# Experts' norm moved into the row copies, tile tables built in pieces, and 14 of 16 images combined between tiles

**Profile.** How to read it: one execution, slowest core, us unless ns; L and a number is a source line. 1 busy time by engine, 2 the same in 40 slices (tenths; PEclk the granted TensorE clock), 3 DMA queues, 4 the chain that set the end, 5 groups by cost and what they waited for, 6 DMA issues and landing times.

```text
span 1170.0 us, 26843 instructions
## 1 busy us (share of the span) xinstructions
PE 1042.0 (89%) x6730; PEld 906.9 (78%) x6731; DVE 650.4 (56%) x2561; ACT 723.3 (62%) x2142; POOL 662.8 (57%) x612
## 2 busy tenths in 40 slices
PE   4778998889999888998769899999999999999990
PEld 2746777777777776777648889999999999999990
DVE  5336787878878787877745622222222222227765
ACT  1256777677677777767545455555555555558883
POOL 0012267776876677786646556666665555555551
PEclk8579999999999999999958899999999999999995
DMA  7001012211222121111021222322222222256755
GB/s 296 5 32 37 37 65 65 69 50 48 73 73 64 61 71 55 47 49 36 31 61 42 64 72 82 119 80 79 79 82 73 72 71 71 69 175 234 276 199 226
DMA packets 50441, 102.05 MB, mean 87 GB/s; under 512 B 12461, under 2 KB 30903, under 8 KB 50129
## 3 DMA queue, kind: packets, MB, share of 16 engines
q1 hardware_dynamic: 31104, 58.93, 16.0%
q0 software_dynamic: 16832, 34.12, 8.4%
q10 hardware_dynamic: 2448, 8.39, 1.8%
HBM read 57.70 MB, written 44.60 MB: 87 GB/s over the span
## 4 chain that ended last, share of the span: by engine, by line
PE 69%; DVE 13%; issue 6%; ACT 4%; POOL 2%; DVEq 1%; DMA 0%; POOLq 0%; ACTq 0%; SPq 0%
PE psum L444 65%; ACT arena L756 4%; PE psum L447 4%; DVE arena L1166 2%; POOL slots_dram L1589 1%; DVE arena L1195 1%; DVE arena L1126 1%; POOL arena L1550 1%; DVE arena L1523 1%; DVE arena L1171 1%; DVE t_all L1230 1%; DVE mi L1280 1%; DVE arena L1514 0%; DVE arena L1139 0%; DVE arena L1275 0%
## 5 line engine op out<-in xcount | busy, mean ns | idle before, releaser
L756 ACT ACTIVATE arena<-psum 128x128 f32<-128x128 f32 (+4 forms) x647 | 272.8, 455 | 348.2 <-PE psum L447 230.8
L444 PE MATMUL psum<-arena 128*128 128x256 f32 (+3 forms) x2104 | 417.6, 337 | 19.4 <-DVE arena L1140 8.5
L1632 POOL DMA_INDIRECT y_dram<-arena x270 | 272.2, 1008 | 198.6 <-issue 112.7
L444 PEld LDWEIGHTS psum<-arena 128*128 128x128 f32 x2104 | 338.5, 197 | 54.7 <-issue 12.4
L1589 POOL DMA_INDIRECT slots_dram<-xn,pos x256 | 259.3, 1013 | 78.6 <-issue 78.6
L444 PEld LDWEIGHTS psum<-w_all,arena 128*128 128x128 f32 x2160 | 263.4, 193 | 7.4 <-issue 0.4
L444 PE MATMUL psum<-w_all,arena 128*128 x2160 | 264.0, 276 | 0.0
L756 ACT ACTIVATE arena<-psum,arena 128x256 f32<-128x256 f32 x540 | 235.3, 474 | 12.3 <-PE psum L444 8.1
L1475 DVE TENSOR_TENSOR arena<-psum,b_all 128x256 f32<-128x256 f32 x135 | 57.3, 425 | 254.3 <-PE psum L444 252.9
L1550 POOL TENSOR_TENSOR arena<-arena,m_half 128x1 f32<-128x1 f32 (+2 forms) x48 | 94.6, 1971 | 139.2 <-DVE arena L1114 104.4
L444 PE MATMUL psum<-wkc,arena 128*128 128x256 f32 (+1 forms) x512 | 115.0, 360 | 0.0
(11 more groups left out here) (167 smaller groups left out, 1000.8 us busy)
## 6 DMA issues: line engine op xcount, KB each, us to landing
arena<-slots_dram SPq DMA_DIRECT2D x135, 132.0 KB, 2.1
arena<-y_dram SPq DMA_DIRECT2D x30, 512.0 KB, 4.5
arena<-in_x SPq DMA_DIRECT2D x16, 512.0 KB, 4.0
t_all<-in_xt SPq DMA_DIRECT2D x16, 512.0 KB
out_dram<-arena ACTq DMA_DIRECT2D x15, 512.0 KB, 3.8
y_dram<-arena POOLq DMA_INDIRECT x270, 2.3
w_all<-in_w SPq DMA_DIRECT2D x2, 2048.0 KB, 13.2
slots_dram<-xn,pos POOLq DMA_INDIRECT x256
```

The costliest lines, as they stand in the source:

```text
L444: return nc.tensor.matmul(o, lhsT, rhs, start=start, stop=stop)
L756: return nc.scalar.activation(o, i, f, **kw)
L1632: g.indirect_dma_start(y_dram, bass.IndirectOffsetOnAxis(ap=XS[q][:, j, P:P + 1].bitcast(U32), axis=0), YS[q][:, j, :], None, bounds_check ...
```

**Starting point.**

- median of 3 runs: 1172.12 us (1169.77 to 1176.71)
- the profiled execution: time, span: 1171.79 us, 1170.0 us
- busy share PE, PEld, DVE, ACT, POOL: 89%, 78%, 56%, 62%, 57%
- chain that ended last: PE 69%, DVE 13%, issue 6%, ACT 4%
- window 620 to 1020 us: busy PE, ACT, DVE: 395.2, 224.0, 122.7 us
- window 1060 to 1100 us: busy PE, ACT, DVE: 40.0, 34.7, 28.1 us
- window 1145 to 1170 us: busy PE, ACT, DVE: 0.0, 9.8, 14.0 us

**Reference program.**

```python
x = x + _L0_conv_ref(_gn(x), wq, wk, wv)          # first block: linear attention
t = _to_tokens(x)
t = t + _L1_attn_ref(_ln_t(t), ...)               # second block
t = t + _L1_ffn_ref(_ln_t(t), ...)                # experts

def _L1_ffn_ref(x, Wr, br, ln_g, ln_b, W1, b1, W2, b2):   # D 128, E 8, H 512
    logits = xt @ Wr + br
    top_p, top_idx = jax.lax.top_k(softmax(logits), 2)
    weights = top_p / top_p.sum(axis=-1, keepdims=True)
    xn = (xt - mu) * jax.lax.rsqrt(var + LN_EPS)
    xe = xn[None, :, :] * ln_g[:, None, :] + ln_b[:, None, :]
    h = gelu(einsum('end,edh->enh', xe, W1) + b1[:, None, :])
    y = einsum('enh,ehd->end', h, W2) + b2[:, None, :]
    out = (weights[:, :, None] * take(y, top_idx)).sum(axis=1)
```

**Change tried.**

- Gain and shift are no longer folded into W1 and b1: the 32 products of TensorE, the eight scalings of ScalarE and the addition to b1 go away. A table `affine` holds per expert the four columns of b1, gain and shift. VectorE copies the six columns of a tile's expert into one of four buffers (`affine_of`, three tiles ahead, with a register load of its own), and ScalarE applies gain and shift in the copy that `rows_in` makes anyway.
- The early table is made in two pieces (`find_early` before turn 16, `place_early` before turn 17), and what only the late table needs is counted behind tile 6 (`count_early`). The late table is made in five more pieces behind tiles 8 to 12, before in two behind tiles 6 and 7.
- The late tiles are sorted in three classes: rows full after 12 images, after 14, and the rest. So 14 images are combined between tiles, from tile 107 to the last, and images 14 and 15 come behind it, loaded and stored in halves.

```diff
+AFF = CHUNKS + 2
+AFF_RING = 4
...
-MIX_FROM = SEEN * TILES + EXPERTS + 5
+MIXED = 14
+MIX_FROM = FFN_TILES - 2 * MIXED
+CLASSES = 3
...
 WEIGHTS = [("w0", 3 * P), ("wqkv", 3 * P), ("wvT", P), ("wout", P), ("bv", 1), ("bqkv_row", 3 * P),
-           ("bout_row", P), ("wr", EXPERTS), ("br_row", EXPERTS), ("ln_gT", EXPERTS), ("ln_bT", EXPERTS),
-           ("b1", EXPERTS * CHUNKS)]
+           ("bout_row", P), ("wr", EXPERTS), ("br_row", EXPERTS), ("affine", EXPERTS * AFF)]
...
-            first = (MIX_FROM // RING + 1) * RING
-            for q in range(RING):
-                sp.wait_ge(y_done[q], 16 * SUB * (SEEN + 1 - (q == RING - 1)))
-            load_y(0)
-            load_y(1)
-            for t in range(first, FFN_TILES):
+            for t in range(MIX_FROM // RING * RING, FFN_TILES):
                 load_slots(at(t))
-                n = (t - first) // 2 + 2
-                if (t - first) % 2 and n < SEEN:
+                n = (t - MIX_FROM - 3) // 2
+                if n == 0 and (t - MIX_FROM) % 2:
+                    for q in range(RING):
+                        sp.wait_ge(y_done[q], 16 * SUB * (SEEN + 1 - (q == RING - 1)))
+                if 0 <= n < MIXED and (t - MIX_FROM) % 2:
                     load_y(n)
+            load_y(MIXED - 1)
             for q in range(RING):
                 sp.wait_ge(y_done[q], 16 * SUB * len(range(q, FFN_TILES, RING)))
-            for n in range(SEEN, IMAGES - 1):
-                load_y(n)
-            q, r = buffer_of(IMAGES - 1)
-            sp.wait_ge(o_ready, 2 * (q + HELD * (r - 1) + 1))
-            for half in range(2):
-                part = slice(half * HALF, (half + 1) * HALF)
-                for buf, first, landed in ((Y1, 0, late_in[half]), (Y2, TOKENS, late_in[2 + half])):
-                    rows = y_dram[first + (IMAGES - 1) * POS:first + IMAGES * POS].rearrange("(p t) c -> p t c", p=P)
+            for k in range(4):
+                n, half = MIXED + k // 2, k % 2
+                q, part = buffer_of(n)[0], slice(half * HALF, (half + 1) * HALF)
+                for buf, first, landed in ((Y1, 0, late1_in[k]), (Y2, TOKENS, late2_in[k])):
+                    rows = y_dram[first + n * POS:first + (n + 1) * POS].rearrange("(p t) c -> p t c", p=P)
                     sp.dma_start(buf[q][:, part, :], rows[:, part, :]).then_inc(landed, 16)
...
-            def before(i):
-                if i == 3:
-                    pe.wait_ge(b1_ready, 1)
-                if i == 1:
-                    pe.wait_ge(ffn_in, 48)
-                    for e in range(EXPERTS):
-                        for c in range(CHUNKS):
-                            k = e * CHUNKS + c
-                            last = mm(PC[:, k:k + 1], w1_all[:, e, c * P:(c + 1) * P], W["ln_bT"][:, e:e + 1])
-                    last.then_inc(lnb_psum, 1)
-            turns(pe, turn_body, IMAGES + 1, before)
...
+            pe.wait_ge(ffn_in, 48)
...
-            def before(i):
-                if i == 2:
-                    act.wait_ge(lnb_psum, 1)
-                    for e in range(EXPERTS):
-                        last = act_of(w1_all[:, e, :], w1_all[:, e, :], ACT.Copy, scale=W["ln_gT"][:, e:e + 1])
-                    last.then_inc(w1_scaled, 1)
-            turns(act, turn_body, IMAGES + 3, before)
...
-                act_of(XT[q % 2], PX, ACT.Copy).then_inc(xt_ready, 1)
+                act.wait_ge(affine_ready, t + 1)
+                affine = AFC[q % AFF_RING]
+                act_of(XT[q % 2], PX, ACT.Identity, bias=affine[:, CHUNKS + 1:AFF], scale=affine[:, CHUNKS:CHUNKS + 1]
+                       ).then_inc(xt_ready, 1)
...
-                act.wait_ge(w1_ready, t + 1)
                 for c in range(CHUNKS):
                     act.wait_ge(h_psum, CHUNKS * t + c + 1)
-                    act_of(H[p][:, c, :], PH[c], ACT.Gelu, bias=B1C[p][:, c:c + 1]).then_inc(h_ready, 1)
+                    act_of(H[p][:, c, :], PH[c], ACT.Gelu, bias=AFC[q % AFF_RING][:, c:c + 1]).then_inc(h_ready, 1)
...
+            def store_late(n, half):
+                q, r = buffer_of(n)
+                act.wait_ge(o_ready, 2 * n + 1 + half)
...
                 k = t - MIX_FROM
-                if 0 <= k < 2 * SEEN:
+                if 0 <= k < 2 * MIXED:
                     weigh_first(k // 2, k % 2)
-                if 2 < k < 2 * SEEN and k % 2 == 1:
+                if 2 < k < 2 * MIXED and k % 2 == 1:
                     store((k - 3) // 2)
-            store(SEEN - 1)
...
-            for half in range(2):
-                weigh_first(SEEN, half)
-            for n in range(SEEN, IMAGES):
-                for half in range(2):
-                    if n + 1 < IMAGES:
-                        weigh_first(n + 1, half)
-                if n < IMAGES - 1:
-                    store(n)
-            for half in range(2):
-                store_late(half)
+            store(MIXED - 1)
+            weigh_first(MIXED, 0)
+            weigh_first(MIXED, 1)
+            store_late(MIXED, 0)
+            weigh_first(MIXED + 1, 0)
+            store_late(MIXED, 1)
+            weigh_first(MIXED + 1, 1)
+            store_late(MIXED + 1, 0)
+            store_late(MIXED + 1, 1)
...
-            def early_tiles():
...
+            def find_early():
                 add_up(cum[:, :], fits[:, :])
-                chain(v.tensor_tensor(behind[:, :, :], bc(number, EXPERTS, 2), bc(cum[:, :], EARLY, 1), ALU.is_ge))
-                v.tensor_reduce(e_at, behind[:, :, :], AX.X, ALU.add)
+                chain(v.tensor_tensor(behind[:, :, :], bc(C["tile_no"], EXPERTS, 2), bc(cum[:, :], EARLY, 1), ALU.is_ge))
+                chain(v.tensor_reduce(e_of[:, :], behind[:, :, :], AX.X, ALU.add))
+            def place_early():
...
                 chain(v.tensor_tensor(mine[:, :, :], behind[:, :, :], bc(fits[:, :], EARLY, 1), ALU.mult))
                 chain(v.tensor_reduce(skip, mine[:, :, :], AX.X, ALU.add))
...
-                chain(v.tensor_tensor(behind[:, :, :], bc(C["iota16"][:, 0:EXPERTS], EARLY, 1), bc(e_at, EXPERTS, 2),
-                                      ALU.is_equal))
-                chain(v.tensor_reduce(start[:, 0:EXPERTS], behind[:, :, :].rearrange("p i e -> p e i"), AX.X, ALU.add))
-                v.tensor_tensor(avail[:, 0:EXPERTS], start[:, EXPERTS:2 * EXPERTS], start[:, 0:EXPERTS], ALU.subtract)
                 dv.drain().then_inc(tab_ready, 1)
-            def find_late():
-                e_at, skip, number = e_of[:, 0:LATE], skip_of[:, 0:LATE], C["tile_no"][:, 0:LATE]
+            def count_early():
+                taken = late_behind.rearrange("p i e -> p (i e)")[:, 0:EARLY * EXPERTS]
...
+                chain(v.tensor_tensor(taken, bc(C["iota24"][:, 0:EXPERTS], EARLY, 1), bc(e_of[:, :], EXPERTS, 2), ALU.is_equal))
+                chain(v.tensor_reduce(start[:, 0:EXPERTS], taken.rearrange("p i e -> p e i"), AX.X, ALU.add))
+                chain(v.tensor_tensor(avail[:, 0:EXPERTS], start[:, EXPERTS:2 * EXPERTS], start[:, 0:EXPERTS],
+                                      ALU.subtract))
+            def count_late():
                 rows_of_experts()
                 count_tiles(0.498, fits[:, :])
-                chain(v.tensor_tensor(avail[:, EXPERTS:2 * EXPERTS], fits[:, :], start[:, EXPERTS:2 * EXPERTS],
...
-                add_up(cum2[:, 0:EXPERTS], avail[:, 0:EXPERTS])
...
+                for k in range(CLASSES):
+                    a, b = k * EXPERTS, (k + 1) * EXPERTS
+                    add_up(cum2[:, a:b], avail[:, a:b])
+                    if k:
+                        chain(v.tensor_scalar(cum2[:, a:b], cum2[:, a:b], cum2[:, a - 1:a], None, ALU.add))
+            def find_late():
+                number = C["tile_no"][:, 0:LATE]
+                chain(v.tensor_tensor(late_behind[:, :, :], bc(number, CLASSES * EXPERTS, 2), bc(cum2[:, :], LATE, 1), ALU.is_ge))
+                chain(v.tensor_reduce(e_of[:, 0:LATE], late_behind[:, :, :], AX.X, ALU.add))
...
                 chain(v.tensor_tensor(late_mine[:, :, :], late_behind[:, :, :], bc(avail[:, :], LATE, 1), ALU.mult))
...
+                chain(v.tensor_reduce(skip_of[:, 0:LATE], late_mine[:, :, :], AX.X, ALU.add))
+                chain(v.tensor_tensor(skip_of[:, 0:LATE], C["tile_no"][:, 0:LATE], skip_of[:, 0:LATE], ALU.subtract))
...
+                chain(v.tensor_tensor(late_behind[:, :, :], bc(C["iota24"], LATE, 1), bc(e_of[:, 0:LATE], CLASSES * EXPERTS, 2),
                                       ALU.is_equal))
                 chain(v.tensor_tensor(late_mine[:, :, :], late_behind[:, :, :], bc(start[:, :], LATE, 1), ALU.mult))
-                chain(v.tensor_reduce(row, late_mine[:, :, :], AX.X, ALU.add))
+                chain(v.tensor_reduce(row_of[:, 0:LATE], late_mine[:, :, :], AX.X, ALU.add))
...
+            def place_late():
...
-                chain(v.tensor_scalar(skip, e_at, float(EXPERTS), float(EXPERTS), ALU.is_ge, ALU.mult))
-                chain(v.tensor_tensor(e_at, e_at, skip, ALU.subtract))
```

(185 more changed lines are left out.)

4 lines of the change are left out of this document (2 added, 2 removed).

**After the run.** Run time went down by 1.2%.

The changed kernel takes 1158.45 us (median of 4 runs, 1156.59 to 1159.22), beside 1172.73 us for the kernel before on the same chip: a ratio of 0.9875, 95% interval 0.9847 to 0.9903. 25 us were forecast, and the time lies just above the range (1139 to 1157).

A forecast was written before the change was run, and what follows sets the result against it. TensorE was taken to bound the kernel nearly everywhere, with gains at the start and behind the last tile. 12 + 2.6 + 3 + 7.4 + 1 - 1 = 25 us, so 1172 - 25 = 1147 us, range 1139 to 1157.

The forecast's parts named there:

- VectorE has room in the tile stretch: Tile stretch: TensorE is kept busy without gaps, while ScalarE and VectorE have room there; no size of its own.
- The start: Start of the kernel: without TensorE's 13.65 us of one-column products the pipeline moves up by about 12 us.
- The early table: Chain between two turns, 585.42 to 587.99 us: counting moved later saves 2.6 us; pieces before turn 16 are only moved.
- The late table in pieces: Late table: cutting it spares most of the 4.3 us TensorE waited on VectorE; 3 us taken.
- The mixed stretch: Between the last tiles: the extra combining may delay the last `y_out` by 1 us.
- The strongest way to the other side: Every tile's path: hand-over of gain and shift costs 0.193 us on each of 135 tiles, 26 us, ending about 1173 us.
- The end: Behind the last tile: four halves fewer at 1.84 us save 7.4 us, first transfer in halves perhaps 1 us.

**Why the prediction had the direction right and the size too large.**

The forecast was 1147 us, 25 us faster, in a range of 1139 to 1157. Measured were 1158.45 us, 14.3 us faster. The gain has three sources: TensorE's products at the start fell away (11.1 us), the stage of the early table is shorter (2.2 us), and only two images instead of four are combined behind the last tile (7.65 us). Two losses on VectorE took back 3.0 us, where the late table is made between tiles, and 5.0 us, where images are combined between tiles; the forecast had a gain of 3 us for the first and a loss of 1 us for the second. Its premise that VectorE has room in the tile stretch held on the tiles between, but not in these two places. Of the 12 us by which the two profiled executions miss the forecast, 6 us lie in the first and 4 us in the second.

- The start: 12 us were forecast from TensorE's 13.65 us of one-column products less VectorE's latency. In the two profiled executions it is 11.06 us at the second image and 11.19 at the last. Right; in three other kernels with the same start the second image came 9.7 to 13.2 us earlier than before, so the miss of 1 us is within what one execution differs from another.
- The early table: 2.6 us were forecast for the counting that moved behind tile 6, and the pieces put ahead of turn 16 were taken as only moved, at no cost. 2.2 us came by tile 6, but by another path, so the number came near by luck. The piece ahead of turn 16 cost 2.4 us of the lead there, and by turn 17 the table work had given 0.8 us in all. 2.3 us came from TensorE's clock: the 18 matmuls that follow took 2.88 us instead of 5.14, at a granted clock of 0.93 where it had been 0.50. All five profiled executions with this early table show the 2.88 us; no run isolates why the clock was higher there. 0.9 us were then lost by tile 6. The three first copies of gain and shift stand in the chain ahead of tile 0 there (608.74 to 611.48 us), and with gain and shift folded back no such loss is seen. The counting itself did not vanish, it became one of the pieces of the next point.
- The late table in pieces: 3 us were to be saved of the 4.3 us for which TensorE waited. This step failed, and it is the larger miss: TensorE now waits 7.8 us for copies of W1, and the tiles lost 3.0 us. The forecast took cutting as enough and priced neither the pieces nor the room behind a tile. Before, two pieces of 4.9 and 5.7 us stood between tiles. The change put six there, of 1.9 to 4.1 us and 17.1 us together: the counting (three instructions, 2.5 us) had moved into this stretch, and the third class made each of seven steps wider, 1128 elements in 1.32 us where 752 took 0.94. VectorE's room was 2.1 us per tile before (195.2 us of waiting for TensorE ahead of 94 `y_out`s from 640 to 1000 us), and what a piece has beyond its room delays the copy of W1 that follows. With the same instructions cut into 14 pieces of at most 1.56 us the wait fell to 0.7 us; with six pieces, but one register load per tile for W1, gain and shift and the copies three tiles ahead, no wait for W1 was left. The second register load of the next point has a share here too: with gain and shift folded back into W1 and the six pieces kept, 1.67 us were lost instead of 3.04.
- The mixed stretch, tile 107 to the last, where images are combined between tiles: a loss of 1 us was forecast, for the last `y_out`, and 5.0 us were lost. This step failed too. The main cause is the register load of its own that VectorE makes per tile for gain and shift, beside the one for W1. Before, VectorE waited 0.97 us per tile for TensorE. The load with its handling and its slower cases (up to 1.19 us, median 0.32; the load ahead of `y_out` took up to 0.95 us too) used that up: from 1050 to 1122 us VectorE never waits for TensorE any more, a turn of its stream takes 3.59 us where no load is slow and more where one is, against 3.73 us of a tile on TensorE. Taking that load away, by copying W1 with gain and shift after one load three tiles ahead, brought the stretch back to the pace of before, and the kernel to 1148.18 us, ratio 0.9794. Folding gain and shift back into W1 did the same for the stretch, with all 14 images combined in it and W1 still copied two tiles ahead, so neither the combining nor the lead of W1 was the cause. Copying gain and shift six tiles ahead with the load kept did not help (ratio 0.9917), so the trouble was not when ScalarE gets them.
- The strongest way to the other side, named as 0.193 us per tile on all 135 tiles for this hand-over, had the right engine and the wrong price. 0.193 us is the mean of the copy of b1's four columns, which the kernel before made too and which fell away; what is new is the register load. It cost nothing on tiles 20 to 107, where VectorE has room, about 5 us on the 28 tiles from 107 on, where it also combines images, and some of the 3 us in the table stretch.
- The end: four halves fewer at 1.84 us and 1 us for halved loads, 8.4 us, against 7.65 measured. Right in the main term. The halved load let the first half start 8.0 us after the last `y_out` instead of 9.0, as forecast, but the second and third halves then waited 1.19 and 0.76 us for their own loads, which was not, and 0.8 us went with that.

Added up: -11.06 - 0.13 - 2.22 + 3.04 + 5.02 - 7.65 = -13.0 us, the difference of the two profiled spans (1170.0 and 1157.0 us).

The Trainium skill, in "Perfetto Trace Analysis", section "Identifying the Most-Contended Engine", takes the busy share as the measure of the bottleneck for VectorE and ScalarE. In the mixed stretch VectorE was busy for 50.5 of 72 us and ScalarE for 61.4 us (1050 to 1122 us), and yet it was VectorE that slowed the tiles; the measurement decides against reading the share alone. The same page's section "DVE / Act Engine Instruction (TENSOR_ADD, Activation, etc)" says that decoding and queueing lie outside the time that the profile reports for an instruction. The trace agrees: 14.3 us of idle time ahead of 18 `y_out`s are marked as issue and belong to no instruction's busy time. Register work stands there too, listed apart: the 18 register loads took 8.3 us and the register operations behind them 3.4 us.

What stays open is why some of VectorE's register loads take up to 1.19 us in the mixed stretch. The rate of the transfers alone is not it: the longest load took 0.50 us in the kernel before, at 264 GB/s in that stretch, 0.61 us with gain and shift folded back, at 278 GB/s, and 0.40 us with one load for W1, gain and shift, at 270 GB/s, against 266 GB/s here. No run here isolates the cause.

**What to carry to other kernels.**

Before work is given to an engine that looks idle, read what its idle time ends on in that very stretch: here idle time that ended on another engine was room (0.97 us per tile), and idle time that ended on its own issue was none. A small copy with a register load of its own costs the load and its handling (0.32 us at the median here, and 0.19 us of register operations) beside the copy's busy time. A table built between tiles was hidden here only when each piece fitted into the room behind one tile, or when what follows it was copied a tile earlier. Before values that are picked by the same index are copied apart, try one register load for all of them: here that was worth 5 us in the mixed stretch.

**What the runs showed of the hardware that was not expected.**

- A register load of VectorE from on-chip memory took 0.30 us in the steady case and up to 1.19 us in the mixed stretch of the changed kernel. With one load fewer per tile the load that remained for W1, gain and shift took at most 0.395 us there.
- The same 18 matmuls took 5.14 us in the kernel before, where the granted clock was 0.50, and 2.88 us with the change, where it was 0.93. Ahead of them TensorE had been busy for 2.64 of 8 us before and for 7.22 of 8 us with the change.
- The stretch from the start to the second image varied between executions of kernels that are the same there. `a_normalise` of image 1 came at 45.11 us with the change, and at 43.02, 46.45 and 43.80 us in three other kernels with the same start. The one-column products took 13.65 us in the kernel before and 12.32 us where they were put back. A gain of a microsecond read from a single pair of traces at the start is not worth much.
